# An iota behind every second gather of a graph layer's edge stage

## The chip, the cores and the metric

One core of a Trainium2 chip runs the kernel. The metric is the device time of one execution, in microseconds (us); the median of three runs is given. TensorE is PE, VectorE is DVE, ScalarE is ACT, GpSimd is POOL, SyncE is SP. A profile shows one execution.

## The reference

A graph attention layer on 6250 nodes with 256 features, 8 heads of 32, and 100000 edges sorted by destination, followed by a feed-forward block and a last layer norm:

```python
q = (x @ Wq.T + bq); k = (x @ Wk.T + bk); v = (x @ Wv.T + bv)       # 6250 x 8 x 32 each
score = clip(einsum('ehd,ehd->eh', q[dst], k[src]) / sqrt(32), -10, 10)
ex = exp(score - segment_max(score, dst)[dst])
alpha = ex / segment_sum(ex, dst)[dst]
wv = segment_sum(alpha[:, :, None] * v[src], dst)                   # 6250 x 256
y = x + wv @ Wp.T + bp
h = gelu(layernorm(y) @ W1.T + b1) @ W2.T + b2                      # 1024 hidden
out = layernorm(x + y + h)
```

## The kernel before

First PE projects all nodes to keys and values, and SP stores them as rows of 512 floats in memory (kv_rows); this takes the first 81 us. Meanwhile GpSimd fetches the x rows of 32 edge tiles (L819). An edge tile is 128 edges; four tiles make a batch, two batches a pair, eight batches a turn: 196 batches in 25 turns.

For each tile of a batch GpSimd issues one gather (L400, called from L844): an indirect DMA that takes 128 row numbers from src_sb and brings 128 rows of kv_rows, 2 KB each, into kv, one edge on each partition. kv holds eight batches. 750 of the 782 tiles come this way; the keys and values of the other 32 are projected by PE from the x rows fetched early, so that their batches issue three gathers (batch 1 issues two) and not four.

The rest of a batch n goes through the engines in this order: PE picks the q rows of the destinations by a one-hot product (q_rows, L933, into quad); DVE multiplies keys by q (products, L1607, waits for the batch's gathers on s_kv), reduces to scores (L1614) and clips (L1621); ACT takes the exponential (L1199, L1200); DVE multiplies the values by it (weight, L1627); PE adds the rows up by destination (sums, L942, which counts s_part); a pair's sums are merged, staged and stored. In between, in the order written out for each engine, the node steps of earlier turns run: projection, layer norm, the feed-forward block, 256 nodes a turn. They go on after the last batch, which makes the end of the kernel.

GpSimd's instructions run in the order written. Before the first gather of batch n it waits for the q rows of batch n - 3 (s_qe), before the third for the sums of batch n - 6 (s_part); each wait is followed by an increment of a counter of its own (s_gate_pool), and each fourth batch begins with a wait for its row numbers (s_src). SP loads the windows of q rows, destination rows, row numbers and node data, and stores results, in its own queue.

Of the kernel before, what the change touches and what calls it, by code (L numbers as in the profile page):

```python
# [4 lines left out]
P = 128  # L5
# [7 lines left out]
TILES = 4  # L13
# [3 lines left out]
WIN = 32  # L17
WINDOW_STARTS = (0, 10, 25, 41)
PAIR_TILES = 2 * TILES
Q_LAG = 3  # L20
SUM_LAG = 6
STORE_ROWS = 80
# [25 lines left out]
def configure(nodes, edges):  # L48
# [25 lines left out]
    CHECKED = PAIRS // 4  # L74
    LAST_TILES = FULL_TILES - (PAIRS - 1) * PAIR_TILES

# [14 lines left out]
def x_tiles(turn, i):  # L91
    if not isinstance(turn, int):
        return (X_TILE,) if i == X_SLOT else ()
    return tuple(t for u, b, t in X_TILES if (u, b) == (turn, i))
# [18 lines left out]
def gnn_program(nc, xT, x, x_src, w_qkvT, b_kv, wpT, b_rows, ln_gb, w1T, b1, w2T, edge_src, edge_dst, edge_dstT,  # L113
# [10 lines left out]
    with ctx:  # L124
        def sb(name, shape, dt=f32, stack=ctx):
            return stack.enter_context(nc.sbuf_tensor(name, shape, dt))

        def sem(name):
            return ctx.enter_context(nc.semaphore(name))

        iota_row = sb("iota_row", [P, P])
        iota_col = sb("iota_col", [P, 1])
        ident = sb("ident", [P, P])
# [28 lines left out]
        onehotT = sb("onehotT", [P, 4, 2 * P], f32r)  # L162
        onehot = sb("onehot", [P, 4, PAIR_TILES, WIN])
        qwin = sb("qwin", [P, 4, 2, C], f32r)
# [32 lines left out]
        beyond = sb("beyond", [P, EDGE_COLS], f32, early)  # L197
        parts = sb("parts", [P, 3, PAIR_TILES + 1], f32, early)
        tile_start = sb("tile_start", [P, 2, TILES], f32, early)
# [49 lines left out]
        s_src = [sem(f"src_in{t}") for t in range(4)]  # L249
        s_drow = [sem(f"dst_rows_in{t}") for t in range(2)]  # L250
        s_iota = sem("iota_in_psum")
        s_tstart = sem("tile_starts_ready")
        s_start = sem("window_starts_ready")
        s_dist = sem("distances_ready")
# [76 lines left out]
        s_gate_pool = sem("gate_pool")  # L331
# [13 lines left out]
        def x_rows(k):  # L345
            if k >= X_EARLY:
                return xg[:, k - X_EARLY]
            return hid[:, k] if k < FC else z[:, k - FC]

        def exists(n, count):  # L350
            return 0 <= n < count if isinstance(n, int) else True

        def turns(eng, body):
            for turn in range(LOOP_FROM):
                body(turn, turn // 2, turn % 2)
            if LOOPED:
                with eng.Fori(LOOP_FROM // 2, LOOP_FROM // 2 + LOOPED) as r:
                    body(2 * r, r, 0)
                    body(2 * r + 1, r, 1)
            for turn in range(LOOP_FROM + 2 * LOOPED, TURNS):  # L360
                body(turn, turn // 2, turn % 2)

        def gathered(n):
            if not isinstance(n, int) or n < SLOTS:
                return TILES
            return sum((n // 2 * PAIR_TILES + 2 * t + n % 2) * P < EDGES for t in range(TILES))

# [6 lines left out]
        def general_tiles(eng, window_start=None, group_start=None, tile=None, window_end=None):  # L374
            with eng.Fori(0, WINDOWS) as w:
                if window_start:
                    window_start(w)
                with eng.Fori(0, HALVES) as g:
                    if group_start:
                        group_start(w * HALVES + g, g)  # L380
                    for i in range(HALF if tile else 0):
                        tile((w * HALVES + g) * HALF + i, w * HALVES + g, i)
                if window_end:
                    window_end(w)
# [14 lines left out]
        def gather_rows(rows, index):  # L399
            return nc.gpsimd.indirect_dma_start(  # L400
                out=rows, out_offset=None, in_=kv_dram,
                in_offset=bass.IndirectOffsetOnAxis(ap=index, axis=0))
# [388 lines left out]
        @block.gpsimd  # L791
        def _(pool):
            nc.gpsimd.memset(ident[:], 0.0).then_inc(s_ident, 1)
            nc.gpsimd.memset(agg_in[:], 0.0).then_inc(s_const, 1)
            nc.gpsimd.memset(x_in[:], 0.0).then_inc(s_const, 1)
            nc.gpsimd.iota(iota_row[:], [[1, P]], base=0, channel_multiplier=0,
                           allow_small_or_imprecise_dtypes=True).then_inc(s_const, 1)
            nc.gpsimd.iota(iota_col[:], [[0, 1]], base=0, channel_multiplier=1,
                           allow_small_or_imprecise_dtypes=True).then_inc(s_const, 1)
            nc.gpsimd.memset(one_col[:], 1.0).then_inc(s_const, 1)  # L800
            nc.gpsimd.iota(node_ends[:], [[SB, CHECKED]], base=FIRST_ROWS, channel_multiplier=0,
                           allow_small_or_imprecise_dtypes=True).then_inc(s_const, 1)
            nc.gpsimd.iota(q_ends[:], [[SB, Q_CHECKED]], base=EARLY_Q * SB - STORE_ROWS, channel_multiplier=0,
                           allow_small_or_imprecise_dtypes=True).then_inc(s_const, 1)
            pool.wait_ge(s_const, 7)
            for i in range(TILES):
                if i:
                    pool.wait_ge(s_placer, i)
                nc.gpsimd.iota(place_row[WIN * i:WIN * (i + 1), :], [[0, 1]], base=WINDOW_STARTS[i],
                               channel_multiplier=1, allow_small_or_imprecise_dtypes=True).then_inc(s_placer, 1)  # L810
            nc.gpsimd.memset(one_rows[:].bitcast(f32), 1.0).then_inc(s_const, 1)
            pool.wait_ge(s_ident, 1)
            pool.wait_ge(s_placer, TILES)
            nc.gpsimd.affine_select(out=ident[:], in_=ident[:], compare_op=ALU.not_equal, fill=1.0,
                                    base=0, pattern=[[-1, P]], channel_multiplier=1).then_inc(s_const, 1)
            pool.wait_ge(s_xsrc, 16)
            for k in range(len(X_TILES)):
                pool.wait_ge(s_mm, min(4 + 14 * k // 9, KV_HALVES))
                nc.gpsimd.indirect_dma_start(  # L819
                    out=x_rows(k), out_offset=None, in_=x,  # L820
                    in_offset=bass.IndirectOffsetOnAxis(ap=x_src_sb[:, k:k + 1], axis=0))\
                    .then_inc(s_xe if k < X_EARLY else s_xg, 16)
            pool.wait_ge(s_chk, 8)
            pool.wait_ge(s_lo, 16)
            for t in range(min(ST_SLOTS, UNITS)):
                pool.wait_ge(s_kvst[t], 16 * (-(-(UNITS - t) // ST_SLOTS)))

            def edges(turn, r, parity):
                for i in range(SLOTS):
                    n = SLOTS * turn + i  # L830
                    buffer = 2 * parity + i // 4
                    if not exists(n, BATCHES):
                        continue
                    if i % 4 == 0:
                        pool.wait_ge(s_src[buffer], 16 * (r + 1))
                    for t in range(gathered(n) - len(x_tiles(turn, i))):
                        col = (i % 4) * TILES + t
                        if t == 0 and exists(n - Q_LAG, BATCHES):
                            pool.wait_ge(s_qe, n - Q_LAG + 1)
                            pool.sem_inc(s_gate_pool, 1)  # L840
                        if t == 2 and exists(n - SUM_LAG, BATCHES):
                            pool.wait_ge(s_part, n - SUM_LAG + 1)
                            pool.sem_inc(s_gate_pool, 1)
                        gather_rows(kv[:, i, t, 0:2 * C], src_sb[:, buffer, col:col + 1]).then_inc(s_kv[i], 16)  # L844

            turns(pool, edges)

            def general():
                def group(n, g):
                    pool.wait_ge(g_src, 16 * (n + 1))  # L850

                def tile(m, n, i):
                    pool.wait_ge(g_turn, m + 1)
                    pool.sem_inc(s_gate_pool, 1)
                    gather_rows(kv[:, 0, 0, 0:2 * C], src_sb[:, 0, i:i + 1]).then_inc(g_kv[i], 16)

                general_tiles(pool, group_start=group, tile=tile)

            on_general(pool, general)
# [586 lines left out]
        def _(dve):  # L1446
# [14 lines left out]
            def by_pair(ap):  # L1461
                return ap.rearrange("p (a t) -> p a t", t=PAIR_TILES)

            def over_tiles(ap):
                return ap.unsqueeze(2).broadcast_to([P, PAIRS, PAIR_TILES])

# [417 lines left out]
```

## Time and profile before

| | us |
|---|---|
| median of three runs | 1115.07 (1109.8 to 1115.13) |
| profiled execution | 1119.06 |
| its span, first to last instruction | 1117.2 |
| first gather of the edge stage | 81.3 |
| last gather | 1047.4 |

The profile belongs to one execution, which was 4.0 us longer than the median; its span lacks 1.9 us of its own time. TensorE's granted clock was 0.956 of full speed over the span.

### The profile page before, as it was taken

The page shows a single profiled execution, that of the slowest core. Times are in us where ns is not written, and L with a number is a line of the kernel's source. Part 1 is how long each engine was busy: PE and PEld are TensorE (multiplying, and loading weights), DVE is VectorE, ACT ScalarE, POOL GpSimd, SP SyncE. Part 2 cuts the span into 40 slices and gives each one's busy share as a digit, 9 for nine tenths or more (in the row PEclk, how much of TensorE's full clock was granted, in tenths as well). Part 3 has the DMA queues.
Part 4 walks back from the last instruction along what each step waited for, and adds up shares of the span by engine and source line. Part 5 has one row for each costly group of instructions (what it writes and reads, how often), then busy time and mean ns, then how long its engine had stood idle before and what let it go on. Part 6 is the DMA issues. An engine that isn't in the chain of part 4 may idle for free.

```text
span 1117.2 us, 25384 instructions
## 1 busy us (share of the span) xinstructions
PE 988.1 (88%) x6188; PEld 648.2 (58%) x6188; DVE 944.9 (85%) x1539; ACT 671.0 (60%) x1936; POOL 747.1 (67%) x800
## 2 busy tenths in 40 slices
PE   7996877998999988989889989989999899899896
PEld 6873334665655655656556556555556556565575
DVE  5963968988889989988988979999999989889943
ACT  3222424775676667667657747757766676677542
POOL 3456756777677777777777767777777777777400
PEclk9997877999899999999989989999999999999999
DMA  9978997998899999999998989999999999999610
GB/s 301 357 260 271 288 319 231 304 302 273 278 310 298 298 304 305 287 291 307 291 302 288 304 259 292 305 280 306 307 286 306 306 309 279 296 311 308 192 36 31
DMA packets 154885, 312.23 MB, mean 279 GB/s; under 512 B 32200, under 2 KB 73126, under 8 KB 154791
## 3 DMA queue, kind: packets, MB, share of 16 engines
q0 software_dynamic: 61536, 200.85, 56.9%
q1 hardware_dynamic: 93254, 110.43, 30.7%
q14 instruction: 73, 0.59, 0.2%
q8 instruction: 22, 0.36, 0.1%
HBM read 270.02 MB, written 41.16 MB: 279 GB/s over the span
## 4 chain that ended last, share of the span: by engine, by line
PE 26%; DVE 26%; issue 23%; DMA 10%; ACT 9%; POOL 3%; SPq 2%; DVEq 1%; ACTq 0%; POOLq 0%
DVE score L1614 9%; DMA kv<-kv_rows,src_sb 7%; PE quad L866 6%; DVE kv L1627 6%; PE bank L482 4%; DVE prod L1607 3%; DMA agg_in<-agg_rows 3%; POOL kv L400 3%; PE bank L502 2%; PE bank L942 2%; PE quad L933 2%; ACT hid L495 2%; PE bank L968 2%; PE bank L921 1%; PE quad L482 1%
## 5 line engine op out<-in xcount | busy, mean ns | idle before, releaser
L400 POOL DMA_INDIRECT kv<-kv_rows,src_sb x750 | 710.4, 947 | 257.5 <-issue 203.8
L1607 DVE TENSOR_TENSOR prod<-kv,quad 128x1024 f32<-128x1024 f32 x196 | 239.1, 1220 | 68.9 <-DMA kv<-kv_rows,src_sb 29.5
L1627 DVE TENSOR_TENSOR kv<-kv,bank 128x1024 f32<-128x1024 f32 x196 | 238.0, 1214 | 3.5 <-ACT kv L1200 3.5
L1614 DVE TENSOR_REDUCE score<-prod 128x32 f32<-128x1024 f32 x196 | 237.7, 1213 | 0.8
L482 PE MATMUL bank<-hT,w_sb 128*128 128x256 f32 x736 | 187.5, 400 | 0.4 <-ACT hid L490 0.4
L502 PE MATMUL bank<-w_sb,hid 128*128 128x256 f32 x736 | 174.4, 386 | 0.0
L933 PE MATMUL quad<-qwin,onehotT 32*128 32x256 f32 x1568 | 102.2, 335 | 66.8 <-DVE prod L1607 60.4
L482 PEld LDWEIGHTS bank<-hT,w_sb 128*128 128x128 f32 x736 | 141.7, 198 | 26.8 <-issue 1.9
L942 PE MATMUL bank<-kv,onehot 128*32 128x264 f32 x1568 | 131.3, 407 | 25.8 <-ACT acc_sb L1214 18.1
L933 PEld LDWEIGHTS quad<-qwin,onehotT 32*128 32x128 f32 x1568 | 61.8, 188 | 158.6 <-issue 80.6
L502 PEld LDWEIGHTS bank<-w_sb,hid 128*128 128x128 f32 x736 | 137.6, 192 | 23.1 <-issue 5.6
L1199 ACT ACTIVATE bank<-clipped 128x32 f32<-128x32 f32 x196 | 38.5, 196 | 162.4 <-DVE kv L1627 128.8
L490 ACT ACTIVATE hid<-bank,b_sb 128x256 f32<-128x256 f32 x184 | 77.1, 470 | 70.1 <-PE bank L482 70.1
L921 PE MATMUL bank<-staged,place 128*128 128x264 f32 x196 | 71.9, 450 | 8.8 <-ACT staged L1208 6.8
L942 PEld LDWEIGHTS bank<-kv,onehot 128*32 128x32 f32 x1568 | 31.7, 109 | 81.8 <-issue 63.4
L866 PE MATMUL quad<-wkv_sb,xT_parts 128*128 128x512 f32 x288 | 66.9, 395 | 0.0
L968 PE MATMUL bank<-wqkv_in,xgT 128*128 128x512 f32 x120 | 65.7, 674 | 0.0
L1214 ACT ACTIVATE acc_sb<-bank 128x264 f32<-128x264 f32 x98 | 37.4, 382 | 41.4 <-PE bank L921 41.2
L866 PEld LDWEIGHTS quad<-wkv_sb,xT_parts 128*128 128x128 f32 x288 | 55.2, 192 | 11.8
L1192 ACT ACTIVATE onehotT<-distance,one_col 128x256 fp32r<-128x256 f32 x98 | 49.8, 508 | 9.1
L454 PE MATMUL bank<-wp_sb,wvT 128*128 128x256 f32 x200 | 55.1, 423 | 0.0
L955 PE MATMUL bank<-wqkv_in,xq_sb 128*128 128x256 f32 x192 | 53.2, 425 | 0.0
(163 smaller groups left out, 1281.7 us busy)
## 6 DMA issues: line engine op xcount, KB each, us to landing
qwin<-q_rows SPq DMA_DIRECT2D x392, 64.0 KB
dst_rows<-edge_dstT SPq DMA_DIRECT2D x50, 256.0 KB, 5.7
q_rows<-q_next SPq DMA_DIRECT2D x25, 512.0 KB, 3.6
kv_rows<-kv_out SPq DMA_DIRECT2D x24, 512.0 KB, 4.3
kv<-kv_rows,src_sb POOLq DMA_INDIRECT x750
agg_rows<-acc_sb SPq DMA_DIRECT2D x98, 82.5 KB
xT_sb<-xT SPq DMA_DIRECT2D x25, 256.0 KB, 5.7
xq_sb<-xT SPq DMA_DIRECT2D x25, 256.0 KB
```

The lines of the kernel that those rows point to most:

```text
L400: return nc.gpsimd.indirect_dma_start(out=rows, out_offset=None, in_=kv_dram, in_offset=bass.IndirectOffsetOnAxis(ap=index, axis=0))
L482: last = nc.tensor.matmul(bank[:, j * SB:(j + 1) * SB], w1_sb[:, k * HIDDEN + f * P:k * HIDDEN + (f + 1) * P], hT[:, k], start=(k == 0), s ...
L490: last = nc.scalar.activation(hid[:, f], bank[:, j * SB:(j + 1) * SB], ACT.Identity, bias=b1_sb[:, f:f + 1])
L502: last = nc.tensor.matmul(bank[:, a * C:(a + 1) * C], hid[:, f, a * P:(a + 1) * P], w2_sb[:, f * C:(f + 1) * C], start=False, stop=(a == 1 ...
L866: last = nc.tensor.matmul(rows, lhsT, rhs, start=(n == 0), stop=(n == len(passes) - 1))
L921: nc.tensor.matmul(bank4[:, 0:ACC], place[:, slot % 2], staged[:, slot % 2], start=True, stop=True)\
L933: last = nc.tensor.matmul(quad[:, i, 0:C], onehotT[rows, slot // 2, cols], qwin[rows, slot // 2, part], start=(part == 0), stop=(part == 1))
L942: last = nc.tensor.matmul(bank4[WIN * i:WIN * (i + 1), 0:ACC], onehot[:, slot // 2, TILES * (slot % 2) + i, :], kv[:, slot, i, C:KVW], sta ...
L968: last = nc.tensor.matmul(bank[:], columns[:, j], wqkv_in[:, j, C:3 * C], start=False, stop=(j == KC - 1))
L1607: nc.vector.tensor_tensor(prod[:, slot % 2].rearrange("p (i c) -> p i c", c=C), kv[:, slot, :, 0:C], quad[:, :, 0:C], ALU.mult).then_inc(s ...
L1614: nc.vector.tensor_reduce(score[:, slot % 2], prod[:, slot % 2].rearrange("p (h d) -> p h d", d=HD), AX.X, ALU.add).then_inc(s_score, 1)
L1627: nc.vector.tensor_tensor(kv[:, slot, :, C:2 * C].rearrange("p i (h d) -> p i h d", d=HD), kv[:, slot, :, C:2 * C].rearrange("p i (h d) -> ...
```

## The change

Behind the second gather of each batch, and behind the last one, GpSimd writes the numbers 0 to 511 to each partition of an idle_rows buffer with an iota. Nothing reads them. The buffer has two halves, for even and odd batches, with a row of 512 floats for each iota of a batch, 8 KB on each partition, and is placed ahead of all other tiles. The last iota of a batch counts s_pause, and at the head of batch n GpSimd waits for the iotas of batch n - 2 before it writes over their rows. The gathers and their waits stay as they are.

```diff
+PAUSE = 512
...
+        idle_rows = sb("idle_rows", [P, 2, TILES // 2, PAUSE])
...
+        s_pause = sem("pauses_done")
...
+            def pause(parity, t):
+                return nc.gpsimd.iota(idle_rows[:, parity, t], [[1, PAUSE]], base=0, channel_multiplier=0,
+                                      allow_small_or_imprecise_dtypes=True)
+
             def edges(turn, r, parity):
                 for i in range(SLOTS):
                     n = SLOTS * turn + i
...
                     if i % 4 == 0:
                         pool.wait_ge(s_src[buffer], 16 * (r + 1))
-                    for t in range(gathered(n) - len(x_tiles(turn, i))):
+                    if exists(n - 2, BATCHES):
+                        pool.wait_ge(s_pause, n - 1)
+                        pool.sem_inc(s_gate_pool, 1)
+                    tiles = gathered(n) - len(x_tiles(turn, i))
+                    for t in range(tiles):
                         col = (i % 4) * TILES + t
...
                         gather_rows(kv[:, i, t, 0:2 * C], src_sb[:, buffer, col:col + 1]).then_inc(s_kv[i], 16)
+                        if t % 2 == 1 or t == tiles - 1:
+                            paused = pause(i % 2, t // 2)
+                    paused.then_inc(s_pause, 1)
```

## Rows read from the trace of the kernel before

**Rows 1.** The page's first part: busy time, share of the span, instructions.
```profile
PE 988.1 (88%) x6188; PEld 648.2 (58%) x6188; DVE 944.9 (85%) x1539; ACT 671.0 (60%) x1936; POOL 747.1 (67%) x800
```

**Rows 2.** Groups: line, engine, count, busy and mean, idle before and releaser.
```profile
L400 POOL DMA_INDIRECT kv<-kv_rows,src_sb x750 | 710.4, 947 | 257.5 <-issue 203.8
L1607 DVE TENSOR_TENSOR prod<-kv,quad 128x1024 f32<-128x1024 f32 x196 | 239.1, 1220 | 68.9 <-DMA kv<-kv_rows,src_sb 29.5
L1614 DVE TENSOR_REDUCE score<-prod 128x32 f32<-128x1024 f32 x196 | 237.7, 1213 | 0.8
```

**Rows 3.** L400 alone: ns min/median/max, first and last start, idle until.
```profile
L400 POOL DMA_INDIRECT kv<-kv_rows,src_sb x750: 940/946/1401, 81.3 to 1047.4; - x188
...
  issue: 203.8, 665
```

**Rows 4.** Timeline of GpSimd: start, length, instruction, idle before and releaser.
```profile
98.35 0.94 POOL L400 DMA_INDIRECT kv<-kv_rows,src_sb  x1 [6.14 <-PE quad L933]
...
1041.13 0.95 POOL L400 DMA_INDIRECT kv<-kv_rows,src_sb  x1 [0.30 <-PE bank L942]
1042.38 0.95 POOL L400 DMA_INDIRECT kv<-kv_rows,src_sb  x1 [0.30 <-issue]
1043.64 0.95 POOL L400 DMA_INDIRECT kv<-kv_rows,src_sb  x1 [0.30 <-issue]
1044.89 0.95 POOL L400 DMA_INDIRECT kv<-kv_rows,src_sb  x1 [0.30 <-PE bank L942]
1046.14 0.95 POOL L400 DMA_INDIRECT kv<-kv_rows,src_sb  x1 [0.30 <-issue]
1047.39 0.94 POOL L400 DMA_INDIRECT kv<-kv_rows,src_sb  x1 [0.30 <-issue]
```

**Rows 5.** Busy time by stretch: PE, PEld, DVE, ACT, POOL, granted clock, DMA, GB/s.
```profile
150.00:200.00 50.00, 38.30 (x218) 21.83 (x216) 38.85 (x62) 20.66 (x67) 29.71 (x32) 0.76 0.86 261
...
300.00:400.00 100.00, 90.38 (x633) 59.12 (x632) 92.99 (x140) 69.88 (x207) 75.62 (x81) 1.00 0.95 299
...
300.00:1048.00 748.00, 675.28 (x4515) 439.92 (x4518) 679.05 (x1051) 510.55 (x1508) 559.92 (x592) 0.98 0.94 297
```

**Rows 6.** Timeline of GpSimd in the first four us: ordinary instructions.
```profile
0.87 0.54 POOL L794 MEMSET agg_in<- 128x528 f32 x1
1.35 0.53 POOL L795 MEMSET x_in<- 128x512 f32 x1
1.92 0.24 POOL L796 IOTA iota_row<- 128x128 f32 x1
2.12 0.14 POOL L798 IOTA iota_col<- 128x1 f32 x1
2.19 0.09 POOL L800 MEMSET one_col<- 128x1 f32 x1
```

**Rows 7.** Timeline about a gather that waited for PE's sums.
```profile
157.26 1.11 PE L942 MATMUL bank<-kv,onehot 128*32 128x264 f32 x8
...
159.19 0.94 POOL L400 DMA_INDIRECT kv<-kv_rows,src_sb  x1 [3.76 <-PE bank L942]
```

**Rows 8.** Timeline of DVE and GpSimd: gathers lengthened in the first stage.
```profile
16.26 0.69 DVE L1449 TENSOR_TENSOR xT_parts<-xT_sb,xT_parts 128x512 fp32r<-128x512 f32 x1
...
16.44 1.49 POOL L819 DMA_INDIRECT hid<-x,x_src_sb  x1 [12.64 <-PE quad L866]
18.23 0.95 POOL L819 DMA_INDIRECT hid<-x,x_src_sb  x1 [0.30 <-PE quad L866]
...
57.94 2.03 POOL L819 DMA_INDIRECT xg<-x,x_src_sb  x1 [1.78 <-PE quad L866]
60.27 1.49 POOL L819 DMA_INDIRECT xg<-x,x_src_sb  x1 [0.30 <-issue]
```

**Rows 9.** Timeline of DVE: the last product.
```profile
1056.25 1.22 DVE L1607 TENSOR_TENSOR prod<-kv,quad 128x1024 f32<-128x1024 f32 x1
```

**Rows 10.** DMA issues: queue, count, median us from issue to landing.
```profile
xg<-x,x_src_sb POOLq DMA_INDIRECT x22, 4.3
```

## The prediction

> **What bounds the kernel now.** I read the page's busy table first. No engine stands at 100%: PE 88%, DVE 85%, POOL 67% [rows 1]. By those shares GpSimd looks like the engine with room, and the pauses look free. The groups by line say otherwise: the 750 gathers of L400 are busy for 710.4 us, and before them GpSimd sat idle for 257.5 us, of which 203.8 us are put down to "issue", 665 times, which is 0.30 us each [rows 2, 3]. So the idle time is not spare time: it is one constant gap in front of nearly each gather. The timeline of GpSimd shows the rhythm: 1041.13, 1042.38, 1043.64, 1044.89, 1046.14, 1047.39, a gather each 1.25 us, 0.95 busy and 0.30 gap, also where a wait for PE stands in between [rows 4]. The first gather starts at 81.3 and the last at 1047.4 [rows 3]: 966.1 us, of which 749 steps of 1.25 make 936.3. The queue of gathers runs at 97% of its own pace; only 29.9 us in the whole stage is waiting for anything else. In the stretch from 300 to 1048 us it is 592 gathers, 740 of 748 us, or 99% [rows 5]. That is what sets the end of the edge stage.
>
> DVE and PE follow close behind: in the same stretch DVE is busy 679 and PE 675 of 748 us, 91% and 90% [rows 5], and DVE's products waited for gathers for 29.5 us in all [rows 2]. So there is no slack to speak of on GpSimd, and some 9% on the others.
>
> **The change, part by part.** *The iotas.* A batch of four gathers gets two (behind the second and the fourth), a batch of three gets two (behind the second and the third), a batch of two gets one. 196 batches, one of them (batch 1, two of whose tiles come from x) with two gathers: 391 iotas. The trace has no iota of 512 columns. The nearest rows are the iota of 128 columns, 0.24 us long, with 0.20 us from its start to the next start, and the one of one column, 0.14 long; a memset of 528 columns is 0.54 long and the next starts 0.48 after it; one of 512 is 0.53 long, the next 0.57 after it [rows 6]. Between the two iotas 127 columns cost 0.105 us, 0.83 ns a column; 384 columns more make 0.32, so 512 columns take 0.24 + 0.32 = 0.56 long and 0.20 + 0.32 = 0.52 in spacing, where the memsets are too.
>
> How much of that 0.52 is added to the 1.25 rhythm? Bounds: below, 0.07, the spacing of an instruction of one column [rows 6], if all the rest runs beside the gathers' own handling; above, 0.52 plus a restart, as the gather behind a wait shows one: PE's sums end at 157.26 + 1.11 = 158.37 and the gather starts at 159.19, 0.82 later, against the 0.30 gap in a row, so up to 0.52 more, together 1.04 [rows 7]. Between them lie 0.22 (the next gather's 0.30 gap runs during the iota) and 0.52 (all in line). I take 0.52, because of what a lengthened gather does: the one at 16.44 took 1.49 instead of 0.95, and the next started at 18.23, again 0.30 behind its end; the one at 57.94 took 2.03 and the next came 0.30 behind it [rows 8]. Were the gap something the sequencer does ahead, the long gathers would have swallowed it. It stands in line with what GpSimd executes, so an iota in between should too: 391 x 0.52 = 203.3 us.
>
> The Trainium skill, "Perfetto Trace Analysis", section "DMA Instruction — SWDGE (GPSIMD)", says that two of GpSimd's eight cores write the descriptors and each core works off its own queue. By that the six others may run the iota early, but the two that bind do it in line, as the rows of long gathers suggest; it is one reason why I give the covered case less.
>
> The same skill's "GPSIMD Engine Reference", section 3.1, has a loop with few operations at 1.03 cycles an element; at 1.2 GHz I estimate 0.44 us for 512 columns from it. The sum by it would be 391 x 0.44 = 172, and the forecast some 31 us lower, 1267; the rows go before it, and I give it 0.12.
>
> *The waits already there.* A later GpSimd takes up its own 29.9 us of waiting. The tenth gather waited 6.14 for PE until 98.35 [rows 4]; five iotas stand before it, 2.6 us, which vanish in that wait, the rest of which stays. The other waits, 29.9 - 5.8 = 24.1, come after enough iotas to be overtaken (3.76 at 159.19, when 23 iotas or 12 us have passed) [rows 7]. Taken up: 26.7.
>
> *The new wait and increment* at the head of each batch, 194 of them: the semaphore is GpSimd's own, for the pauses of two batches back, which its in-order queue has passed. Behind it in the queue stand the batch's gathers, for which DVE's products wait. The waits there are already cost nothing in a row: with a release by PE the gap is 0.30 as without [rows 4]. Zero; at 0.07 each, were that cover gone, 14 us.
>
> *The shared work on DVE.* Two-input operations of DVE lengthen a gather beside them: L1449 runs from 16.26 to 16.95, and the gather of 16.44 is 0.54 longer [rows 8]. In the edge stage the gathers' median is 946 ns, the shortest 940, the longest 1401 [rows 3], so DVE's three long operations, which run all through the stage, do not do this. Zero; if L1614 held every iota that met it (237.7 us of some 1145 [rows 2], 391 x 0.21 x 0.6), 50 us. An iota that holds DVE is hidden in DVE's 9%, which becomes 25%.
>
> *PE's clock.* PE will be idle more. At 150 to 200 us it was busy 38.3 of 50 us with a granted clock of 0.76, at 300 to 400 busy 90.4 of 100 with 1.00 [rows 5]. In the longer stretch, 748 + 0.52 x 309 = 909 us, PE's 675 us at 0.98 are 74%; at 0.76 they would be 870, just under 909. So PE hardly becomes the bound, but the gathers will meet some waits for it, as they do at 159.19. I put in 11 us, a little above the 8 (748 - 740) that GpSimd waits from 300 us on; bounds 0 and 30.
>
> *The tail.* The last gather starts at 1047.39, its product at 1056.25, 8.9 us later [rows 4, 9], because DVE has a backlog. Rows gathered from x landed 4.3 us from issue [rows 10]. With DVE waiting at each batch the product follows the landing: 4.5 us off the 69 us behind the last gather.
>
> **Sum.** Span 1117.2 + 203.3 - 26.7 - 4.5 + 11 = 1300.3; the profiled execution took 1119.06, 1.9 beyond its span, and lies 4.0 above the median of the three runs, 1115.07. So 1302.2 - 4.0 = 1298.2, say 1298.
>
> **The rivals.**
> - *Covered gap, 0.22 an iota.* The next gather is prepared while the iota runs. For it: behind a wait 0.82 pass from PE's end to the gather, in a row 0.30, so part of the preparation does run ahead. Against: the gap that survives long gathers. 391 x 0.22 = 86, less 25.2 and 4.5, plus 3 for PE: span 1176.5, time 1174.
> - *Not slower.* GpSimd's two gaps of 0.30 in a pair of gathers hold 0.60, more than 0.56 of iota; if the rhythm of 1.25 is the sequencer's and the iota fits into those gaps, only 0.07 is left: 391 x 0.07 = 27, less 24.5 and some 2 at the tail: 1116. It decides below 0.077 an iota, (24.5 + 5.6) / 391. For it: the sizes fit. Against: the same survival of the gap. Faster only if it is nearer nothing, and then at most by the 29 us of waits and backlog.
> - *Restart, 1.04 an iota.* Every gather behind an iota starts as behind a wait. 391 x 1.04 = 407, less 29.3 and 4.5, plus 11: span 1501, time 1499. Against: part of 0.82 is the way of PE's signal, and a preparation can run during the iota.
>
> **Chances.** Forecast (0.44 to 0.62 an iota, 1265 to 1345) 0.62, with the 0.12 of the shorter iota in it; covered gap 0.18 (1160 to 1200); not slower 0.08; restart and other costs above 0.65 an iota 0.12. The range 1160 to 1355 leaves out the not-slower case, most of the restart and a little of the covered gap: about 0.2. A measurement tells 0.5%, 5.6 us, from no change: faster 0.03, same 0.05, slower 0.92.
>
> **What would show it.** In the profile after: 391 iotas of about 0.56 us; the start of the first to the start of the third gather of a steady batch 3.0 us instead of 2.5 (2.7 in the covered case, 2.6 in the third, 3.5 with a restart); POOL's busy time up by some 215 us; products waiting for gathers by far more than 29.5 us, DVE at some 75% of the stretch; last gather near 1235; the lag waits of GpSimd mostly gone; PE's granted clock below 0.956. It is wrong if the iota's columns cost otherwise than 0.83 ns, if the gap moves under the iota, or if gathers alone behind an iota are longer than 0.95.

## The result, and the profile after

The changed kernel takes 1270.06 us (median of ten runs, 1267.22 to 1273.37) against 1111.91 of the kernel before (ten runs, 1107.24 to 1118.83): a ratio of 1.1418, interval 1.1391 to 1.1445, 158 us more. The forecast was 1298. The profiled execution took 1268.33, with a span of 1266.5, 149.3 more than the span before; the execution profiled before lies 7 us above the median of the ten and above each of them.

The page's busy table and the costliest groups (line, engine, count, busy and mean, idle before and its releaser), with the new line numbers: L403 is the gather, L1621 the product, L832 the iota.

```profile
PE 1073.0 (85%) x6188; PEld 685.4 (54%) x6188; DVE 963.6 (76%) x1539; ACT 677.2 (53%) x1936; POOL 978.4 (77%) x1191
...
L403 POOL DMA_INDIRECT kv<-kv_rows,src_sb x750 | 716.8, 956 | 177.7 <-issue 142.2
L1621 DVE TENSOR_TENSOR prod<-kv,quad 128x1024 f32<-128x1024 f32 x196 | 239.3, 1221 | 220.4 <-DMA kv<-kv_rows,src_sb 161.2
...
L832 POOL IOTA idle_rows<- 128x512 f32 x391 | 225.0, 575 | 3.3
```

391 iotas of 0.575 us, as many as counted and a little longer than the 0.56 forecast. DVE's products now wait 161.2 us for gathers, where it was 29.5 [rows 2]. DVE fell from 85% to 76% busy, and that is not DVE doing less: it does the same instructions and waits. GpSimd reads only 77%, and is what the others wait for.

The timeline of GpSimd in the steady part shows how the time is made (start, length, instruction, idle before and releaser):

```profile
599.67 0.96 POOL L403 DMA_INDIRECT kv<-kv_rows,src_sb  x1 [0.16 <-POOL idle_rows L832]
600.93 0.95 POOL L403 DMA_INDIRECT kv<-kv_rows,src_sb  x1 [0.30 <-issue]
601.88 0.58 POOL L832 IOTA idle_rows<- 128x512 f32 x1
602.62 0.96 POOL L403 DMA_INDIRECT kv<-kv_rows,src_sb  x1 [0.16 <-issue]
603.89 0.95 POOL L403 DMA_INDIRECT kv<-kv_rows,src_sb  x1 [0.30 <-issue]
604.84 0.57 POOL L832 IOTA idle_rows<- 128x512 f32 x1
605.58 0.96 POOL L403 DMA_INDIRECT kv<-kv_rows,src_sb  x1 [0.16 <-POOL idle_rows L832]
```

Two gathers and an iota take 2.955 us (599.67 to 605.58 is two such groups), two gathers alone took 2.50 [rows 4]: an iota adds 0.455. The iota begins in the moment the gather ends, and the gather behind it starts 0.16 after the iota's end; between two gathers the gap is 0.30 as before. So 0.575 + 0.16 stand where 0.30 stood, which makes 0.435, and some 0.14 of the gap has gone under the iota; the other 0.02 of the 0.455 are the gather behind the iota, which takes 0.96 and not 0.95, and rounding.

The gathers' line alone (ns min/median/max, first and last start, idle until) gives the rest of the sum:

```profile
L403 POOL DMA_INDIRECT kv<-kv_rows,src_sb x750: 942/956/1411, 81.3 to 1201.2; - x188
...
  PE quad L947: 5.8, 9
  PE bank L956: 2.9, 11
```

The last gather starts 153.8 us later than before, 1201.2 against 1047.4 [rows 3]. The iotas make 391 x 0.455 = 177.9; the missing 24.1 are put down to waits that GpSimd had before and no longer has. Taken so they are a remainder, but the trace bears them out: gaps before gathers that are longer than the usual 0.30 (0.16 behind an iota) hold 29 us beyond it before, 16 of them, and 5 after, 3 of them. Behind the last gather 65.3 us are left, where it was 69.8: 4.5 less. 177.9 - 24.1 - 4.5 = 149.3, the whole difference of the spans.

### The profile page after: what moved, and what is told of

The parts are those of the page before. It is cut to its first block and busy times, and to the rows that moved or that the text cites. A ratio compares the mean times of both kernels' runs of the same rounds, so it can differ in the third digit from the quotient of the medians.

```text
span 1266.5 us, 25987 instructions
## 1 busy us (share of the span) xinstructions
PE 1073.0 (85%) x6188; PEld 685.4 (54%) x6188; DVE 963.6 (76%) x1539; ACT 677.2 (53%) x1936; POOL 978.4 (77%) x1191
## 5 line engine op out<-in xcount | busy, mean ns | idle before, releaser
L403 POOL DMA_INDIRECT kv<-kv_rows,src_sb x750 | 716.8, 956 | 177.7 <-issue 142.2
L1621 DVE TENSOR_TENSOR prod<-kv,quad 128x1024 f32<-128x1024 f32 x196 | 239.3, 1221 | 220.4 <-DMA kv<-kv_rows,src_sb 161.2
L832 POOL IOTA idle_rows<- 128x512 f32 x391 | 225.0, 575 | 3.3
L485 PE MATMUL bank<-hT,w_sb 128*128 128x256 f32 x736 | 194.6, 411 | 0.4 <-ACT hid L493 0.4
L505 PE MATMUL bank<-w_sb,hid 128*128 128x256 f32 x736 | 190.3, 412 | 0.0
L505 PEld LDWEIGHTS bank<-w_sb,hid 128*128 128x128 f32 x736 | 148.4, 207 | 28.9 <-issue 7.2
L956 PE MATMUL bank<-kv,onehot 128*32 128x264 f32 x1568 | 136.6, 422 | 31.9 <-ACT acc_sb L1228 22.1
L485 PEld LDWEIGHTS bank<-hT,w_sb 128*128 128x128 f32 x736 | 146.3, 204 | 28.7 <-issue 2.2
L982 PE MATMUL bank<-wqkv_in,xgT 128*128 128x512 f32 x120 | 90.1, 893 | 0.0
L457 PE MATMUL bank<-wp_sb,wvT 128*128 128x256 f32 x200 | 67.2, 494 | 0.0
L1635 DVE TENSOR_SCALAR clipped<-score 128x32 f32<-128x32 f32 x196 | 51.5, 263 | 6.9
```

What stands on the lines that cost most here:

```text
L403: return nc.gpsimd.indirect_dma_start(out=rows, out_offset=None, in_=kv_dram, in_offset=bass.IndirectOffsetOnAxis(ap=index, axis=0))
L485: last = nc.tensor.matmul(bank[:, j * SB:(j + 1) * SB], w1_sb[:, k * HIDDEN + f * P:k * HIDDEN + (f + 1) * P], hT[:, k], start=(k == 0), s ...
L505: last = nc.tensor.matmul(bank[:, a * C:(a + 1) * C], hid[:, f, a * P:(a + 1) * P], w2_sb[:, f * C:(f + 1) * C], start=False, stop=(a == 1 ...
L832: return nc.gpsimd.iota(idle_rows[:, parity, t], [[1, PAUSE]], base=0, channel_multiplier=0, allow_small_or_imprecise_dtypes=True)
L956: last = nc.tensor.matmul(bank4[WIN * i:WIN * (i + 1), 0:ACC], onehot[:, slot // 2, TILES * (slot % 2) + i, :], kv[:, slot, i, C:KVW], sta ...
L982: last = nc.tensor.matmul(bank[:], columns[:, j], wqkv_in[:, j, C:3 * C], start=False, stop=(j == KC - 1))
```

## The experiments

**e1: iotas of one column.** Is it the iota's length, or that it is there?

```diff
-                return nc.gpsimd.iota(idle_rows[:, parity, t], [[1, PAUSE]], base=0, channel_multiplier=0,
+                return nc.gpsimd.iota(idle_rows[:, parity, t, 0:1], [[1, 1]], base=0, channel_multiplier=0,
```

> The iotas write one column and not 512; buffer, waits and count of iotas stay. Theory, GpSimd's time in line: an iota of one column is 0.13 us long and the gather behind an iota starts 0.16 after its end, together 0.29 against the gap of 0.30 that it replaces, so nothing is added and the time is that of the kernel before, 1105 to 1118 us. Rival, the alternation of kinds of instruction, the new wait or the moved addresses cost by themselves: a good part of the 158 us stays, 1150 or more.

1115.11 us against 1107.40, ratio 1.0058 (1.0028 to 1.0087): 0.6% is left of 14.2%. The buffer, the new wait, the counter and 391 more instructions are all still in. The timeline of GpSimd shows where the 0.6% can come from:

```profile
703.55 0.96 POOL L403 DMA_INDIRECT kv<-kv_rows,src_sb  x1 [0.16 <-POOL idle_rows L832]
704.81 0.95 POOL L403 DMA_INDIRECT kv<-kv_rows,src_sb  x1 [0.30 <-PE bank L956]
705.77 0.15 POOL L832 IOTA idle_rows<- 128x1 f32 x1
706.07 0.96 POOL L403 DMA_INDIRECT kv<-kv_rows,src_sb  x1 [0.15 <-issue]
707.33 0.95 POOL L403 DMA_INDIRECT kv<-kv_rows,src_sb  x1 [0.30 <-issue]
708.28 0.16 POOL L832 IOTA idle_rows<- 128x1 f32 x1
708.59 0.96 POOL L403 DMA_INDIRECT kv<-kv_rows,src_sb  x1 [0.16 <-POOL idle_rows L832]
```

From 703.55 to 708.59 two groups take 5.04 us, 2.52 each: such an iota adds 0.02 us, close to the hundredth in which the timeline counts; 391 of them make 8 us, about what was measured.

**e2: iotas of 896 columns.**

```diff
-PAUSE = 512
+PAUSE = 896
```

> Iotas of 896 columns. Theory: at 0.83 ns a column 384 more columns add 0.32 us to the 0.455 that an iota added to the rhythm; 391 x 0.774 = 303, less some 25 of waits taken up and 4.5 at the tail, 1385 us (1375 to 1395). Rival, what costs is that an iota is there at all and hardly its length: under 1320.

1388.21 us, ratio 1.2528 (1.2478 to 1.2578), 281 us more. In GpSimd's timeline the group of two gathers and an iota takes 3.28:

```profile
700.00 0.96 POOL L403 DMA_INDIRECT kv<-kv_rows,src_sb  x1 [0.16 <-POOL idle_rows L832]
701.27 0.94 POOL L403 DMA_INDIRECT kv<-kv_rows,src_sb  x1 [0.30 <-issue]
702.22 0.90 POOL L832 IOTA idle_rows<- 128x896 f32 x1
703.28 0.96 POOL L403 DMA_INDIRECT kv<-kv_rows,src_sb  x1 [0.16 <-issue]
```

So 0.78 us is added by an iota of 0.896, 0.455 by one of 0.575, 0.02 by one of 0.149: in all three the length less about 0.12. From 512 to 896 columns the length grows by 0.32 us for 384, 0.84 ns a column. Length decides; that an iota is there costs next to nothing.

**e3: one iota for a batch, behind its last gather.**

```diff
-                        if t % 2 == 1 or t == tiles - 1:
+                        if t == tiles - 1:
```

> One iota of 512 columns for a batch, behind its last gather: 196 and not 391. Theory: 196 x 0.455 = 89 us, less some 25 of waits that GpSimd had before and 3 at the tail, so +61: 1173 us (1163 to 1183); not half of the 158, since the waits are taken up only once. Rival, cost in proportion to the iotas: half of 158, 1191.

1189.2 us, ratio 1.0747 (1.0700 to 1.0794): 82 us more, not the 61 expected (1163 to 1183), and close to half of the whole, where the rival had put it. The miss is in the waits taken up. 196 x 0.455 = 89; only some 7 were given back, tail included. The expectation took the 25 us of waits from the profile of the kernel before, whose execution was 12 us longer than the median of the runs beside this one; and this kernel's own trace still has GpSimd waiting for PE:

```profile
L403 POOL DMA_INDIRECT kv<-kv_rows,src_sb x750 | 715.9, 955 | 207.4 <-issue 167.7 <-POOL idle_rows L832 20.8 <-PE bank L956 10.1
```

First start 80.2, 749 steps of 1.25 and 89.2 of iotas would put the last gather at 1105.7; it starts at 1116.3, so 10.6 more were left. Of these 6.5 lie in six gaps that are longer than usual; the rest is a step some 5 ns above 1.25. Between the two profiled executions the spans differ by 66, near the 61. That a typical run of the kernel before waits less than the profiled one is seen only indirectly: e5 below, whose time and rhythm are those of the kernel before, has 16 us in such gaps, and not 29. With 16 instead of 29 the expectation would have been some 74; the other 8 us stay open.

**e4 and e6: iotas only in the first six turns, and only from turn 6 on.** Is the cost spread evenly, and is it the same in the turns where PE's clock is low?

```diff
# e4
-                        if t % 2 == 1 or t == tiles - 1:
+                        if isinstance(turn, int) and turn < LOOP_FROM and (t % 2 == 1 or t == tiles - 1):
...
# e6
-                        if t % 2 == 1 or t == tiles - 1:
+                        if not (isinstance(turn, int) and turn < LOOP_FROM) and (t % 2 == 1 or t == tiles - 1):
```

Not shown are the lines that leave out the wait for s_pause where no iotas are, and in e6 count s_pause without one.

> Iotas only in the first six turns (48 batches, 95 iotas), none later. Theory: 95 x 0.455 = 43 us in GpSimd's line, of which some 15 vanish in the waits for PE that GpSimd has in these turns: +28 against the kernel before (+20 to +36). Rival, PE sets the pace of the first turns at its lower clock and the iotas hide there: under +10.

> The other part alone: iotas from turn 6 on (148 batches, 296 iotas), none before; the counter is raised by hand in the first turns. Theory: 296 x 0.455 = 135 us, hardly anything of it taken up, less 4 at the tail: +125 (+117 to +133), and with the first turns' part together the 158 of the whole change. Rival, the later turns have slack that the whole change used up: under +105.

e4 takes 1140.96, ratio 1.0285 (1.0231 to 1.0338), 31 us more; e6 takes 1238.23, ratio 1.1156 (1.1091 to 1.1221), 128 us more. Together 159, where the whole change costs 158: the parts add up. Of 95 x 0.455 = 43 us in the first turns 12 are taken up, of 135 in the later ones 7, tail included. The early iotas do not hide behind PE, although its granted clock is lower there: 0.87 from 81 to 300 us of the kernel before, 0.98 from 300 to 1000.

**e5: a memset of one column behind each gather, no iotas.** Can another instruction shorten the gap between two gathers? The gap behind an iota, 0.16, suggested it.

```diff
-                return nc.gpsimd.iota(idle_rows[:, parity, t], [[1, PAUSE]], base=0, channel_multiplier=0,
-                                      allow_small_or_imprecise_dtypes=True)
+                return nc.gpsimd.memset(idle_rows[:, parity, 0, t:t + 1], 0.0)
...
-                        if t % 2 == 1 or t == tiles - 1:
-                            paused = pause(i % 2, t // 2)
+                        paused = pause(i % 2, t)
```

Not shown: idle_rows has one float for each gather of a batch.

> No iotas; behind each of the 750 gathers GpSimd writes one column by a memset (0.09 us long in the first stage), with the new wait. Theory, if what stands between two gathers is a handling of the second that another instruction can cover in part (the gap behind an iota is 0.16, between two gathers 0.30): 0.09 + 0.16 = 0.25 in place of 0.30, a rhythm of 1.20, 37 us less on GpSimd, of which DVE and PE at some 91% let through most: 1080 to 1100. Rival, the memset is one more instruction in line and the gap stays: 750 x 0.09 = 68 less 25, 1150 to 1160; no change between the two if 0.14 of the gap moves behind the memset's start, 1112.

1108.1 us, ratio 0.9993 (0.9960 to 1.0026): neither gain nor loss, the third of the cases expected. In GpSimd's timeline the rhythm is 1.25, to the hundredth the one of before:

```profile
703.18 0.95 POOL L403 DMA_INDIRECT kv<-kv_rows,src_sb  x1 [0.19 <-issue]
704.12 0.12 POOL L832 MEMSET idle_rows<- 128x1 f32 x1
704.43 0.95 POOL L403 DMA_INDIRECT kv<-kv_rows,src_sb  x1 [0.19 <-POOL idle_rows L832]
```

0.12 of memset and 0.19 of gap stand in the place of 0.30: 750 instructions for nothing. So about 0.12 of the gap can be filled, and 0.16 to 0.19 stood in front of the next gather behind both kinds of instruction that were tried. What the engine does in that rest, no row shows.

**e7 and e8: one gather fewer in each batch of turns 6 to 23, with the iotas and without.** What do the iotas cost where GpSimd has room, and how far behind GpSimd are the others?

```diff
+def short(turn):
+    return 1 if not isinstance(turn, int) or LOOP_FROM <= turn < LOOP_FROM + 2 * LOOPED else 0
...
-                    tiles = gathered(n) - len(x_tiles(turn, i))
+                    tiles = gathered(n) - len(x_tiles(turn, i)) - short(turn)
```

Not shown are the count of tiles that the products wait for, which falls by one, and the choice of the tile left out, which changes from turn to turn.

> The changed kernel, but in turns 6 to 23 each batch fetches one tile fewer and uses that tile's rows of the turn before again (144 gathers less; the result is another one). A turn's line on GpSimd is then 23 x 1.25 + 15 x 0.455 = 35.6 us, below the 31 x 1.25 = 38.75 of the kernel before. Theory, the iotas cost GpSimd's time in line and nothing else: in these turns they are free, the others set the pace, and only the +28 of the first turns stays: 1090 to 1110, and 20 to 45 above the same without iotas. Rival, the iotas slow others too (DVE's port, DMA): 1130 or more, over 60 above the same without iotas.

> The kernel before with the same 144 gathers left out (each batch of turns 6 to 23 uses one tile's rows of the turn before again; the result is another one), no iotas. GpSimd's line is 28.75 us a turn. Theory, GpSimd sets the pace of the kernel before and DVE and PE stand some 9% behind: 1.5 to 2.7 us a turn are won, 1060 to 1080. Rival, DVE, PE or their order set it: within 1% of the kernel before.

e8 takes 1090.18, ratio 0.9824 (0.9764 to 0.9883); e7 1124.6, ratio 1.0145 (1.0088 to 1.0202). e8 lies 10 us above its expected range and e7 15, and their difference, 34 us, within the one expected for it. e8 fits neither of its two cases: more is won than the rival's 1%, and less than the theory's 30 to 50 us. 373 iotas are in e7, and e4 has shown that the 95 of the first turns alone cost 31, and the 8 of the last turn make another 4: so the 270 in the shortened turns cost next to nothing. The groups of GpSimd (e8 first, then e7) show the room:

```profile
L404 POOL DMA_INDIRECT kv<-kv_rows,src_sb x606 | 580.4, 958 | 358.7 <-issue 167.6 <-PE quad L939 147.3 <-PE bank L948 43.7
```

```profile
L407 POOL DMA_INDIRECT kv<-kv_rows,src_sb x606 | 580.2, 957 | 175.7 <-issue 105.3 <-PE quad L952 38.4 <-PE bank L961 19.8
L836 POOL IOTA idle_rows<- 128x512 f32 x373 | 214.8, 576 | 3.1
```

Without iotas GpSimd now waits for PE's q rows, 147.3 us; with them 38.4. The iotas have moved into the wait. That e8 wins only 1.8%, though a quarter of the gathers of its 144 batches is gone, says how close the others stood: busy time from 300 to 1000 us of e8 (PE, PEld, DVE, ACT, POOL, clock, DMA, GB/s) has DVE at 94%, where the kernel before had 91% [rows 5].

```profile
300.00:1000.00 700.00, 638.58 (x4345) 418.06 (x4344) 655.84 (x1010) 490.92 (x1458) 414.12 (x431) 1.00 0.82 254
```

The same row answers a rival that the experiments were not made for. In the kernel before the DMA engines were 94% busy in this part [rows 5], and they, not GpSimd's queue, might have set the spacing of the gathers. In e8 they are at 82%, and of two gathers in a row the second still starts 1.25 us behind the first, with the same median of 946 ns for a gather; in the changed kernel they are at 83%, and the time follows GpSimd's line. So the spacing does not come from the load on the DMA engines.

None of the versions that compute the whole result beat the kernel before.

## Why the prediction was right

- *What bounds the kernel.* Right: the 0.30 "issue" in front of each gather is part of GpSimd's line, not room. e1 to e4 and e6 make the time follow the added length, and e8 shows the end moving forward when gathers go. What the prediction read as "some 9%" of slack on the others is worth less: 1.8% when GpSimd is relieved. DVE's idle share holds waits that GpSimd is not the cause of: in e8 it is still idle for 6%, while GpSimd itself waits for PE.
- *The iota: 0.52 forecast, 0.455 measured.* This is the term that was mis-sized: 391 x 0.065 = 25 us. The step behind it, that the gap "stands in line with what GpSimd executes", held for the larger part: the covered case (0.22) did not come, the restart (1.04) did not, and the not-slower case, which needed 0.56 us to fit into two gaps, fell with them. But some 0.12 of the 0.30 can be filled by another instruction, as e5 shows by itself, and the iota filled it: what the prediction named as a sign of being wrong, "the gap moves under the iota", came true in part. Its rows for the gap were gathers behind gathers, also the long ones [rows 8]; the shorter gap behind another kind of instruction was in none of them. The length, 0.575, was 0.015 longer than forecast.
- *The Trainium skill's two places.* The Trainium skill, "Perfetto Trace Analysis", section "DMA Instruction — SWDGE (GPSIMD)", has two cores write the descriptors, each with an execution queue of its own. The iota that begins in the moment the gather ends agrees with that; which cores ran it early or late, no row shows. The estimate from the Trainium skill, "GPSIMD Engine Reference", section 3.1, 0.44 us an iota and 1267 in all, came nearer to 1270 than 1298 did, but by chance. As a rate it fits: 1.03 cycles at 1.2 GHz make 0.86 ns a column by estimate, and e2 has 0.84. As a length it is too small: the iota takes 0.575, and 0.455 is what is left of that when 0.12 lie in the gap.
- *Waits taken up: 26.7 forecast, 24.1 measured* between the two profiled executions. The term belongs to the execution: e3 and e5 speak for a smaller one in a typical run.
- *PE's clock: 11 forecast, nothing seen.* The granted clock fell from 0.956 to 0.887 over the span, and PE's work grew from 988 to 1073 us, but the gathers waited for PE only 20 times, 8.7 us in all, the usual gaps included. PE had the room that the slower gathers left.
- *The tail: 4.5 forecast, 4.5 measured.* The last product starts 4.3 us behind the last gather, where it was 8.9 [rows 4, 9]:

```profile
1205.46 1.22 DVE L1621 TENSOR_TENSOR prod<-kv,quad 128x1024 f32<-128x1024 f32 x1
```

- *The new wait:* zero, as e1 and e5 carry it and stand at 0.6% and 0.
- *The number.* The span was forecast at 1300.3 and measured at 1266.5, 33.8 less: 25.4 from the iota and 11 from PE's clock, against 2.6 from the waits. The times differ by only 28, because the forecast took the profiled execution 4.0 us above the median, and this one lay 1.7 below it. The range, 1160 to 1355, held the covered gap as well; that the time lies in it says little. What speaks for the mechanism is the 0.455 in the trace, within the forecast's 0.44 to 0.62 but near its lower end.

## What to carry to other kernels

An engine at 67% busy can be the one that sets the pace: look for a constant gap in front of a repeated instruction and count it with the instruction (750 x 1.25 us against a stage of 966). What such a queue gets in addition costs its length, less what fits into the gap, here about 0.12 us; a memset of that length was free. When other engines stand close behind, slowing the pacing one costs nearly in full (149 of 178 us here), and relieving it wins little (1.8% for a quarter of the gathers in 18 of 25 turns).

## What the runs showed of the hardware

DVE's clip, a tensor_scalar of 32 columns from SBUF to SBUF, is lengthened by the iotas. In the groups by line, first of the kernel before, then of e1 with one column, of the changed kernel, and of e2 with 896:

```profile
L1621 DVE TENSOR_SCALAR clipped<-score 128x32 f32<-128x32 f32 x196 | 40.1, 204 | 6.9
```

```profile
L1635 DVE TENSOR_SCALAR clipped<-score 128x32 f32<-128x32 f32 x196 | 38.9, 198 | 6.9
L522 DVE TENSOR_SCALAR root<-root 128x4 f32<-128x4 f32 x23 | 4.2, 184 | 0.8
```

```profile
L1635 DVE TENSOR_SCALAR clipped<-score 128x32 f32<-128x32 f32 x196 | 51.5, 263 | 6.9
L522 DVE TENSOR_SCALAR root<-root 128x4 f32<-128x4 f32 x23 | 7.6, 330 | 0.8
L526 DVE TENSOR_TENSOR root<-root 128x4 f32<-128x4 f32 x23 | 3.9, 168 | 0.8
```

```profile
L1635 DVE TENSOR_SCALAR clipped<-score 128x32 f32<-128x32 f32 x196 | 63.5, 324 | 6.9
L521 DVE TENSOR_SCALAR root<-mv 128x4 f32<-128x4 f32 x23 | 12.1, 527 | 0.1
L529 DVE TENSOR_TENSOR root<-root 128x4 f32<-128x4 f32 x23 | 4.8, 207 | 0.8
L522 DVE TENSOR_SCALAR root<-root 128x4 f32<-128x4 f32 x23 | 4.2, 181 | 0.8
```

204 without iotas, then 198, 263 and 324 ns: the mean grows with the iota's length, and also with their number (235 ns in e3, with half as many). Not every clip grows: the median stays at 182 ns in all four, and the longest takes 0.43, 0.40, 0.68 and 1.61 us. In the kernel before 25 of the 196 take over 0.25 us, each of them beside a gather. The eight of e2 that take over 1.1 us all start beside a gather, the iota follows that gather without a gap, and the clip ends 0.03 to 0.05 us behind the iota's end: the longest runs from 991.18 to 992.79, the gather from 990.89 to 991.84 and the iota on to 992.74. So such a clip waits out both. Which of the small tensor_scalars is hit depends on where it falls: L522 goes from 184 to 330 ns with the 512 columns and is back at 181 with the 896, where L521 takes 527. The two-input tensor_tensor on the same four columns keeps its 168 ns, with L529 of e2 as the exception: 20 of its 23 take 0.21 or 0.22 us, and at each of these a gather, which reads row numbers from SBUF, starts 0.01 to 0.02 us later. The products take 1221 ns, where it was 1220.

The Trainium skill, "SBUF — State Buffer", section "SBUF: two separate sides", describes a port pair shared by DVE and GpSimd, held for a whole instruction, which DVE needs in its two-port mode, or for two SBUF inputs, and the latter only against a GpSimd instruction that reads SBUF. An iota only writes. The rows agree, down to the clips that wait out a whole iota and the two-input L529 beside gathers, if those tensor_scalars run in that mode, which no row shows.

The clips are 196 x 0.065 = 13 us longer in all in the changed kernel than in e1, but that is not 13 us lost: of the 66 that take over 0.25 us there, 24 have DVE's next instruction begin over 0.1 us before they end. The sum of the result closes without them.
